# Routing of the first expert layer, moved from a stage of its own into the steps of the first attention

### What does this kernel compute?

```python
# h: [8, 512, 192]; first layer's attention with 12 heads, then the first expert layer
h = embedding(x)
h = h + attention0(layernorm(h))          # causal, rotary, per sequence
xn = layernorm(h)
# first expert layer: gate, top 2 of 8 experts
logits = gelu(xn @ w1 + b1) @ w2 + b2
routing = softmax(logits); topv, topi = top_k(routing, 2)
sparse = one_hot(topi) * topv; sparse = sparse / (sum(sparse) + 1e-8)
z = gelu(xn @ down_w[e] + down_b[e]); expert_out = z @ up_w[e]
h = h + layernorm(xn + sum_e(expert_out * sparse)) * gamma + beta
h = h + attention1(layernorm(h))          # 12 heads of 64
h = h + experts1(layernorm(h))            # top 2 of 8, width 768
```

### What was edited?

A new function `routing` holds the same arithmetic for one sequence of 4 tiles, cut into pieces that are called at steps 67 to 103 after a sequence's start, on all engines, in the first attention's loop; the routing of a sequence thus runs beside the attention of the next ones. The experts' row counts are carried from one sequence to the next (`seen`). As the first tile of each expert is not known before the end, each sequence's slot list is built for 256 columns (8 experts x 32 tiles), with one-hot marks in float32r, and summed in SBUF. `conclude`, behind the attention, computes each expert's first tile and picks the 71 columns with a matmul. The normalized rows are written by ScalarE and sent to memory for each sequence at its step 91. The routing tiles take SBUF space: the first attention keeps the probabilities of 6 heads and not of 8, and the second those of 6 blocks and not of 8, with finer waits. The second expert layer still uses `route` and `assign`.

```diff
+def routing(nc, ctx, tag, hid, const, w, first_layer, scratch, table, pipe):
+    T, E = TILES, EXPERTS
...
+    def take_stats(dve, q, ts):
+        for k in range(2):
+            wait_taken(dve, ("O", (q, k)))
+        for t in ts:
+            nc.vector.bn_stats(stats[:, t, :], hid[:, q * T + t, :]).then_inc(s["stats_done"], 1)
+    def moments(dve, q):
+        if q:
+            dve.wait_ge(s["rstd_done"], 4 * q)
+        for t in range(T):
+            dve.wait_ge(s["stats_done"], q * T + t + 1)
+            nc.vector.bn_aggr(mv[:, t, :], stats[:, t, :]).then_inc(s["moments_done"], 1)
+    def root(pool, q):
+        pool.wait_ge(s["moments_done"], T * (q + 1))
+        if q:
+            pool.wait_ge(s["rows_done"], T * q)
+        nc.gpsimd.tensor_scalar(rstd[:, 0, :], mv[:, :, 1], LN_EPS, None, ALU.add).then_inc(s["rstd_done"], 1)
+        pool.wait_ge(s["rstd_done"], 4 * q + 1)
+        nc.gpsimd.tensor_tensor(rstd[:, 0, :], rstd[:, 0, :], const["neg_half"][:, 0:T], ALU.pow
+                                ).then_inc(s["rstd_done"], 1)
...
+    def normalize(act, q, ts):
+        act.wait_ge(s["rstd_done"], 4 * (q + 1))
+        if q:
+            wait_filled(act, ("RX", (q - 1, 1)))
+            act.wait_ge(s["sent"], 16 * q)
+        for t in ts:
+            nc.scalar.activation(rows[:, t, 0:DIM], hid[:, q * T + t, :], ACT.Identity, bias=rstd[:, 1, t:t + 1],
+                                 scale=rstd[:, 0, t:t + 1]).then_inc(s["rows_done"], 1)
+    def turn(pe, q, half, o):
+        pe.wait_ge(s["rows_done"], T * (q + 1))
+        part = slice(0, CA) if half == 0 else slice(CA, DIM)
+        for t in range(T):
+            ins = nc.tensor.transpose(o[0:part.stop - part.start, t * P:(t + 1) * P], rows[:, t, part],
+                                      const["ident"][:, :])
+        return ins
+    def copy_a(act, q):
+        use = ("RX", (q, 0))
+        wait_filled(act, use)
+        if q:
+            wait_filled(act, ("RN", (q - 1, 1)))
+        nc.scalar.copy(xTa, bank(use)).then_inc(taken(use), 1)
...
+    def gate(pe, q, o):
+        for half in range(2):
+            wait_taken(pe, ("RX", (q, half)))
+        nc.tensor.matmul(o[0:GATE_HID, :], w["gate_a"][:, :], xTa, start=True, stop=False)
+        return nc.tensor.matmul(o[0:GATE_HID, :], w["gate_b"][:, :], xTb, start=False, stop=True)
+    def open_gate(act, q):
+        use = ("RG", q)
+        wait_filled(act, use)
+        if q:
+            wait_filled(act, ("RL", q - 1))
+        nc.scalar.activation(gT[0:GATE_HID, :], bank(use)[0:GATE_HID, :], ACT.Gelu,
+                             bias=w["gate_bias"][:, 0:1]).then_inc(taken(use), 1)
+    def logits(pe, q, o):
...
+        for t in range(T):
+            tok, lg = slice(t * P, (t + 1) * P), o[:, t * E:(t + 1) * E]
+            if first_layer:
+                ins = nc.tensor.matmul(lg, gT[:, tok], w["gate2"][:, :], start=True, stop=True)
+        return ins
+    def shift(dve, q):
+        use = ("RL", q)
+        wait_filled(dve, use)
+        lg = bank(use)[:, 0:T * E].rearrange("p (t e) -> p t e", t=T)
+        chain(dve, nc.vector.tensor_reduce(top[:, :], lg, AX, ALU.max))
+        nc.vector.tensor_tensor(e[:, :, :], lg, top[:, :].unsqueeze(2).broadcast_to(wide),
+                                ALU.subtract).then_inc(taken(use), 1)
+    def exponential(act, q):
+        wait_taken(act, ("RL", q))
+        nc.scalar.activation(e[:, :, :], e[:, :, :], ACT.Exp).then_inc(s["exp_done"], 1)
+    def choose(dve, q):
+        dve.wait_ge(s["exp_done"], q + 1)
+        chain(dve, nc.vector.tensor_reduce(norm[:, :], e[:, :, :], AX, ALU.add))
+        chain(dve, nc.vector.reciprocal(norm[:, :], norm[:, :]))
+        chain(dve, nc.vector.tensor_tensor(e[:, :, :], e[:, :, :], norm[:, :].unsqueeze(2).broadcast_to(wide),
+                                           ALU.mult))
+        for t in range(T):
+            ins = nc.vector.max(best[:, t, :], e[:, t, :])
+        chain(dve, ins)
+        for t in range(T):
+            ins = nc.vector.max_index(where[:, t, :], best[:, t, :], e[:, t, :])
+        chain(dve, ins)
+    def mark(dve, q):
+        chain(dve, nc.vector.tensor_copy(wheref[:, :, :], where[:, :, :]))
+        if q:
+            wait_filled(dve, ("RC", q - 1))
+        for k in range(2):
+            ins = nc.vector.tensor_tensor(picked[:, k], const["places"][:, 0:1, :].broadcast_to(wide),
+                                          wheref[:, :, k:k + 1].broadcast_to(wide), ALU.is_equal)
+        chain(dve, ins)
+        nc.vector.tensor_tensor(both[:, :, :], picked[:, 0], picked[:, 1], ALU.add).then_inc(s["marked"], 1)
+    def weigh(dve, q):
+        chain(dve, nc.vector.tensor_tensor(norm[:, :], best[:, :, 0], best[:, :, 1], ALU.add))
+        if first_layer:
+            chain(dve, nc.vector.tensor_scalar(norm[:, :], norm[:, :], 1e-8, None, ALU.add))
+        chain(dve, nc.vector.reciprocal(norm[:, :], norm[:, :]))
...
+    def send(sp, q):
+        sp.wait_ge(s["weighed"], q + 1)
+        part = slice(q * T, (q + 1) * T)
+        view = scratch["src"][0:BATCH * SEQ, :].rearrange("(t p) c -> p t c", p=P)
+        sp.dma_start(view[:, part, :], rows[:, :, :]).then_inc(s["sent"], 16)
...
+    def count(pe, q, o):
+        pe.wait_ge(s["marked"], q + 1)
+        marks = both[:, :, :].rearrange("p t e -> p (t e)")
+        nc.tensor.matmul(o[:, 0:T * E], const["before"][:, :], marks, start=True, stop=True)
+        return nc.tensor.matmul(o[:, T * E:2 * T * E], const["ones"][:, :], marks, start=True, stop=True)
+    def place(dve, q):
+        use = ("RC", q)
+        wait_filled(dve, use)
+        ahead = bank(use)[:, 0:T * E].rearrange("p (t e) -> p t e", t=T)
+        total = bank(use)[:, T * E:2 * T * E].rearrange("p (t e) -> p t e", t=T)
+        chain(dve, nc.vector.tensor_copy(seen[:, 0, :], seen[:, T, :]))
+        for t in range(T):
+            chain(dve, nc.vector.tensor_tensor(seen[:, t + 1, :], seen[:, t, :], total[:, t, :], ALU.add))
+        nc.vector.tensor_tensor(both[:, :, :], ahead, seen[:, 0:T, :], ALU.add).then_inc(taken(use), 1)
+        wait_taken(dve, use)
+        ins = nc.vector.tensor_tensor(picked[:, :], picked[:, :],
+                                      both[:, :, :].unsqueeze(1).broadcast_to([P, 2, T, E]), ALU.mult)
+        chain(dve, ins)
+        chain(dve, nc.vector.tensor_reduce(rank[:, :, :], picked[:, :], AX, ALU.add))
+    def split_rank(dve, q):
+        if first_layer:
+            part = slice(q * T, (q + 1) * T)
+            nc.vector.tensor_copy(table["rank"][:, :, part], rank[:, :, :])
+            for k in range(2):
+                nc.vector.tensor_copy(table["expert"][:, k, part], wheref[:, :, k])
+        chain(dve, nc.vector.tensor_scalar(tile[:, :, :], rank[:, :, :], 1.0 / P, -(P - 1) / (2 * P),
+                                           ALU.mult, ALU.add))
...
+        chain(dve, nc.vector.scalar_tensor_tensor(rank[:, :, :], tile[:, :, :], -float(P), rank[:, :, :],
+                                                  ALU.mult, ALU.add))
+        for k in range(2):
+            ins = nc.vector.scalar_tensor_tensor(tile[:, k, :], wheref[:, :, k], float(BATCH * T), tile[:, k, :],
+                                                 ALU.mult, ALU.add)
+        ins.then_inc(s["ranked"], 1)
+        dve.wait_ge(s["ranked"], q + 1)
+    def make_ranks(dve, q, k):
+        if k:
+            wait_filled(dve, ("RN", (q, 0)))
+        else:
+            wait_filled(dve, ("RL", q))
+        nc.vector.tensor_tensor(rank_mark[:, :, :], const["iota"][:, 0:P].unsqueeze(1).broadcast_to([P, T, P]),
+                                rank[:, k, :].unsqueeze(2).broadcast_to([P, T, P]), ALU.is_equal
+                                ).then_inc(s["rank_made"], 1)
+    def make_columns(dve, q, k):
+        for t in range(T):
+            nc.vector.tensor_scalar(column_mark[:, t, :], const["iota"][:, :], tile[:, k, t:t + 1],
+                                    const["token"][:, t:t + 1], ALU.is_equal, ALU.mult).then_inc(s["column_made"], 1)
+    def number(pe, q, k, o):
+        n = 2 * q + k
+        pe.wait_ge(s["rank_made"], n + 1)
+        pe.wait_ge(s["column_made"], T * (n + 1))
+        for t in range(T):
+            ins = nc.tensor.matmul(o[:, 0:2 * P], rank_mark[:, t, :], column_mark[:, t, :], start=(t == 0),
+                                   stop=(t == T - 1))
+        return ins
+    def collect(dve, q, k):
+        use = ("RN", (q, k))
+        wait_filled(dve, use)
+        got, total = bank(use)[:, 0:2 * P], table["order"][:, :]
+        chain(dve, nc.vector.tensor_scalar(later[:, :], got, 0.0, float(q * SEQ), ALU.is_gt, ALU.mult))
+        chain(dve, nc.vector.tensor_tensor(later[:, :], got, later[:, :], ALU.add))
+        nc.vector.tensor_tensor(total, total, later[:, :], ALU.add).then_inc(taken(use), 1)
+        wait_taken(dve, use)
...
+        book(b + 76, "RX", (q, 0))
+        book(b + 77, "RX", (q, 1))
+        book(b + 80, "RG", q)
```

(148 more changed lines are left out.)

146 lines of the change are left out of this document (120 added, 26 removed).

### What does the profiler show before the change?

One profiled execution on the slowest core, in us unless ns is written; L12 is line 12 of the kernel. 1 busy time (PEld: TensorE's weight loads), 2 busy tenths in 40 slices (PEclk: granted clock), 3 DMA queues, 4 the chain that ended last, 5 costly groups with the idle time before them and its releaser, 6 DMA issues. The chain is left out here.

```text
span 2276.0 us, 32655 instructions
## 1 busy us (share of the span) xinstructions
PE 1871.2 (82%) x10332; PEld 1316.5 (58%) x10332; DVE 1352.6 (59%) x3222; ACT 763.1 (34%) x1465; POOL 996.6 (44%) x744
## 2 busy tenths in 40 slices
PE   0488888896558893799999999999984479999995
PEld 0366666674346683455555655556544367777774
DVE  3455555562365764588888889887663444444442
ACT  0034444453212431354444445444430002222221
POOL 7422222210124343577576675755441044444442
PEclk9889999998657997799999999999996559999998
DMA  3122221221212221000000000000004212222222
GB/s 99 28 57 43 43 43 42 44 44 55 71 57 61 75 91 61 25 4 22 15 8 19 5 22 12 11 1 1 1 1 208 92 33 36 37 39 38 38 38 74
DMA packets 68578, 96.25 MB, mean 42 GB/s; under 512 B 12893, under 2 KB 53250, under 8 KB 67267
## 3 DMA queue, kind: packets, MB, share of 16 engines
q1 hardware_dynamic: 46004, 63.35, 9.7%
q0 software_dynamic: 21648, 30.69, 6.5%
q10 hardware_dynamic: 768, 0.20, 0.0%
HBM read 51.19 MB, written 26.87 MB: 34 GB/s over the span
## 5 line engine op out<-in xcount | busy, mean ns | idle before, releaser
L304 DVE CUSTOM_DVE_ANT_0 a_junk<-a_scores,attn0.causal_wide 128x128 f32<-128x128 f32 (+3 forms) x384 | 180.9, 488 | 192.4 <-PE a_scores L576 191.5
L912 POOL TENSOR_TENSOR c_sums<-c_sums,c_probs 128x1024 f32<-128x1024 f32 x96 | 229.5, 2391 | 118.1 <-ACT c_probs L969 115.8
L969 ACT ACTIVATE c_probs<-c_turned 128x1024 f32<-128x1024 f32 x192 | 197.0, 1026 | 226.1 <-PE c_turned L1112 226.1
L746 DVE TENSOR_REDUCE c_nmax<-c_scores 128x2 f32<-128x1024 f32 x192 | 230.4, 1200 | 68.1 <-PE c_scores L1098 66.4
L428 ACT ACTIVATE a_probs<-a_turned 128x512 f32<-128x512 f32 (+3 forms) x384 | 162.6, 441 | 209.1 <-PE a_turned L590 203.3
L1545 POOL DMA_INDIRECT ffn_acc<-ffn_y,ffn_order x71 | 112.6, 1586 | 195.5 <-ACT ffn_y L1643 189.6
L1536 POOL DMA_INDIRECT ffn_x<-ffn_src,ffn_order x142 | 137.7, 970 | 128.6 <-DVE ffn_weight L1598 85.8
L772 DVE RECIPROCAL c_den<-c_den 128x128 f32<-128x128 f32 x192 | 179.4, 939 | 13.1 <-ACT c_den L1007 12.9
L1136 PE MATMUL c_y_ps<-c_probs,c_v 128*64 128x512 f32 x768 | 183.5, 598 | 0.2 <-ACT c_y L1009 0.2
L912 POOL TENSOR_TENSOR c_sums<-c_probs 128x1024 f32<-128x1024 f32 x48 | 113.9, 2373 | 127.2 <-ACT c_probs L969 127.1
L1577 DVE COPY ffn_mxTa<-ffn_mxT_ps 128x128 f32<-128x128 f32 x142 | 41.2, 290 | 215.1 <-PE ffn_mxT_ps L1664 215.1
(11 more groups left out here) (290 smaller groups left out, 4383.0 us busy)
## 6 DMA issues: line engine op xcount, KB each, us to landing
ffn_y<-ffn_y SPq DMA_DIRECT2D x71, 96.0 KB
ffn_src<-ffn_xn_all SPq DMA_DIRECT2D x16, 392.0 KB, 5.5
a_k_stack<-a_hi SPq DMA_DIRECT2D x48, 128.0 KB, 3.1
a_q_stack<-a_hi SPq DMA_DIRECT2D x96, 64.0 KB, 2.8
ffn1.up<-in_L_up SPq DMA_DIRECT2D x1, 4608.0 KB, 27.8
a_k_stack<-a_lo SPq DMA_DIRECT2D x24, 128.0 KB, 3.1
a_q_stack<-a_lo SPq DMA_DIRECT2D x48, 64.0 KB, 2.2
c_z<-ffn_src SPq DMA_DIRECT2D x8, 384.0 KB, 3.2
```

The costliest lines, as they stand in the source:

```text
L304: nc.vector.tensor_tensor_reduce(junk[:, m % 2, 0:(q + 1) * P], rows_ps[:, m % 2, 0:(q + 1) * P], w["causal_wide"][:, (T - 1 - q) * P:T * ...
L746: nc.vector.tensor_reduce(nmax[:, u % 2, t:t + T + 1:T], rows_ps[:, :, :], AX, ALU.max).then_inc(s["max_done"], 1)
L912: nc.gpsimd.tensor_tensor(total, before, probs[:, u % 2, j, :, :], ALU.add).then_inc(s["summed"], 1)
L969: nc.scalar.activation(probs[:, u % 2, j, :, :], cols_ps[:, :, :], ACT.Exp, scale=D1 ** -0.5).then_inc(s["exp_done"], 1)
```

### How long did it take before?

| | |
|---|---|
| time, median of 3 runs | 2276.26 us (2275.71 to 2280.39) |
| the profiled execution | 2277.82 us, span 2276.0 us |
| TensorE (PE) busy | 1871.2 us, 82% |
| VectorE (DVE) busy | 1352.6 us, 59% |
| ScalarE (ACT) busy | 763.1 us, 34% |
| GpSimd (POOL) busy | 996.6 us, 44% |
| mean granted clock of TensorE | 0.908 |

### What happened to the run time?

The edit cost 2.7% of the run time.

The changed kernel takes 2336.99 us (median of 4 runs, 2335.61 to 2346.65) against 2275.99 us: 61 us slower, ratio 1.0273, 95% interval 1.0242 to 1.0303.

What follows compares the result with a forecast made beforehand. The prediction took the 142.5 us routing stretch as wholly on the path and TensorE as nearly full in the attention. It summed 2276 - 85 + 38 + 2 = 2231 us, range 2206 to 2260.

Steps and rivals of the forecast that it cites:

- what the overlapped attention loses: First attention's loop: the added routing costs 5 to 6 us for each of seven overlapping sequences, 38 us.
- What stays behind the attention: Last residual to first expert matmul: one sequence's routing and the conclusion stay, 57 of 142.5 us, so 85 us leave.
- up to the logits: Behind the last residual: half a routing pass with its statistics and root, 14 us.
- VectorE's chain: Behind the last residual: the chain of VectorE steps at an eighth of the width, 12 us.
- the two rounds of marks and matmuls: Behind the last residual: two rounds of marks and matmuls for the last sequence, 7 us.
- the conclusion, the weights and the gather: Before the first expert matmul: about twenty short VectorE steps 12 us, block edges and gather 8, mostly hidden expert weights 4.
- The set-up: Set-up for the moved routing: costs 2 us.
- The smaller probability buffers: Both attentions: the buffers free their blocks before TensorE's order needs them, so they cost nothing.
- TensorE's own work: First attention: transposes, gate, logits, counts and slot list add some 4 us a sequence; most shows, as TensorE is nearly full.
- VectorE's lumps overrun its spare time by a little: First attention: 12 us of VectorE work a sequence, in 1 to 2 us lumps over thirteen steps, slightly exceeds its spare time.
- The rival for a slower kernel: First attention: routing waits stall three engines in order; VectorE's and ScalarE's work shows, 12 to 14 us a sequence, 2288 us; chance of slower 0.06.

### Why was the prediction wrong?

The prediction was 2231 us, faster by 45; the kernel came out at 2337, slower by 61. The signs of the large terms were right, and one of them was a quarter of its size: what the overlapped attention loses, 38 us said and 140 measured.

**The main cause.** The overlapped attention lost 140 us, and the stretch behind it gained 86. The loss comes in the main from VectorE's routing work, which TensorE has to wait for: with that work away from six sequences and TensorE's reads of it put some steps later, the kernel took 2256 us, 81 less than the change. Per sequence (means of four in the middle, from residual to residual; time at 1.2 GHz is worked out from the granted clock c, with the two levels of 1.2 and 2.4 GHz, as 2 (1 - c) of the length):

| kernel | length us | TensorE busy | idle | at 1.2 GHz | median us |
|---|---|---|---|---|---|
| before | 56.91 | 49.4 | 7.5 | 7 | 2276 |
| the change | 76.08 | 61.5 | 14.6 | 23 | 2337 |
| same work, TensorE's fills 4 to 5 steps behind VectorE's work | 70.66 | 61.2 | 9.5 | 22 | 2298 |
| change without VectorE's routing in six sequences | 67.38 | 59.4 | 8.0 | 17 | 2289 |
| without it and with the later fills | 61.74 | 55.6 | 6.1 | 10 | 2256 |
| without it and without most of TensorE's routing | 60.53 | 52.2 | 8.4 | 10 | 2251 |

A fill is a group of matmuls that TensorE writes to one PSUM bank at a booked step. Four of the rows tell the two causes apart. VectorE's routing work, from the choice of the experts to the slot list, costs a sequence 8.7 us with the change's bookings and 8.9 with the later ones; the close bookings cost 5.4 us with that work and 5.6 without it (the later ones also spread VectorE's pieces over 28 steps and not 15). The kernels without VectorE's work leave the routing of six sequences out. Together they are 14.3 of the 19.2 us that a sequence became longer. The other 4.8 stay with the routing work of TensorE and ScalarE and what is left of the lower clock.

Seen from TensorE, of the 19.2 us 7.1 are idle time and 12.1 busy time. With VectorE's routing away and the fills later, the busy time falls from 61.5 to 55.6 us with all the matmuls still there, so about 6 us of it were old and new matmuls at the lower clock; the other 6 are the routing's own matmuls and what is left of the lower clock. A rough split of the loss is thus one third waits, one third clock and one third work. The clock isn't a matter of the waits at the fills alone: with these gone and VectorE's work kept, the time at 1.2 GHz was still 22 us.

**What stays behind the attention: 57 us said, 56.7 measured.** The sum is right, in part by luck, as its terms erred both ways: up to the logits 14 us were said and 15.5 measured, for VectorE's chain 12 and 7.5, for the two rounds of marks and matmuls 7 and 9.4, for the conclusion, the weights and the gather 24 and 24.3. The set-up was said to cost 2 us; up to the first sequence's end 0.4 is lost. The smaller probability buffers were said to cost nothing; alone they measured 0.9995 (0.9986 to 1.0005).

**TensorE's own work: 4 us a sequence said.** At the granted clock of the kernel before, a sequence without VectorE's part and with the later fills had 5.2 us more busy time and 3.9 more length. Right. (The sequence itself was taken as 62 us, from the start of the attention; one in the middle is 56.9. No term hangs on it.)

**"VectorE's lumps overrun its spare time by a little": the step that failed.** The work itself was near (12 us said, 14.3 measured). But its price was set at 1 to 2 us a sequence by comparing it with VectorE's spare time, as if TensorE could run on meanwhile. It measured 8.7 us by its removal, and the close bookings 5.4 more. TensorE's program is one sequence of instructions, and no later matmul ran in the 2.5 us in which the counts waited for their marks. The change puts the slot list's matmuls one and two steps after the column marks, and the counts two steps after the marks. VectorE reaches its routing piece of a step only behind the row maximum that is issued in that step, which needs scores of TensorE, so the two engines take turns there: 2.5, 2.1, 1.3 and 1.6 us of waits in one sequence. The kernel with the same instructions and later fills took 2297.8 us, 39 less. That run also shows what later fills can't do: TensorE then waits for the row maxima that stand behind the routing in VectorE's queue (19.7 us in four sequences, 6.7 in the change). VectorE is busy for 46 of 70.7 us there, and for 2.1 to 2.8 of each 3 us where the counts are made.

**The clock was left out of the sum.** The rows read before the prediction had a granted clock of 0.93 in the attention and 0.50 in a stretch in which TensorE was idle. A pipeline mostly at 2.4 GHz was priced as if it stayed so. In the change TensorE was busy 2.0 and 1.3 of 3 us as the clock fell. Without VectorE's routing, fills that waited 2.2 us a sequence in all, never more than 1.1 at once, went with 17 us at 1.2 GHz; with them moved it was 10 us, and a sequence was 5.6 us shorter. The Trainium skill, in "TensorE: Matmul & The Clock Gate", section "A second HAM failure mode: psum-queue depth-cycling", tells of a kernel whose short idle times between groups of matmuls let the clock swing between its two levels; this case's traces agree, with 17 us against 10, but the same short waits with 7 transposes in place of the routing's 32 matmuls went with 10 us too. What the clock alone costs can be estimated, as sequences of one and the same kernel differ in it: 75.0 us with 21 at 1.2 GHz against 79.2 with 30 in the change, 65.2 with 10 against 68.1 with 19 without VectorE's work, 69.1 with 17 against 71.2 with 24 with the later fills. A microsecond at 1.2 GHz thus went with 0.3 to 0.5 us of length, and the change's 16 us more of it with some 4 to 7 of its 19. No run held the clock up and kept the waits.

**The rival for a slower kernel was the right one, in part.** It had the waits in order stall all engines, so that all of VectorE's and ScalarE's work shows, 95 us and 2288 us in the end, at 6 in 100. The cost was higher still, 140 us. By the prediction's own sizes (12 us of VectorE, 6 of ScalarE, 4 of TensorE) all of the work would have been 22 us a sequence and not 12 to 14, and 20 were lost; that this is near is partly luck, as the lower clock makes up a part of it. ScalarE's table loads had no share: without them the same sequence took 75.01 us, with them 75.05. The rest of ScalarE's and GpSimd's routing work was not taken away in any run; with VectorE's and most of TensorE's away a sequence was 3.6 us longer than before, which bounds it.

### What carries over to other kernels?

Work that is moved from a stage of its own into a pipeline is priced by where the bottleneck's queue meets it, not by the helper's spare time: for every new instruction of the full engine, count the steps between it and the helper's work that it reads, and whether that work stands behind something that itself needs the full engine. Book such reads several steps later, and keep long runs of helper work away from what the pipeline asks of the same engine. Add the clock to the sum: a new hole in TensorE's work can cost more behind it than the hole (here 2.2 us of waits a sequence, and 5.6 us of length). The Trainium skill, in "Perfetto Trace Analysis", section "Optimization Strategy", says that interleaving stretches with different limits may help; here it cost 2.7%, and with VectorE's part left out of six sequences and the fills spaced the kernel was 1% faster than before. That kernel doesn't compute the routing; no run shows a complete one that gains.

### What did the runs show of the hardware?

The clock of TensorE fell where no single wait was long: with waits of 0.4 to 1.1 us and TensorE busy 2.19 of 3 us, it went to 1.2 GHz for about 7 us, in three of four sequences of the kernel without VectorE's routing work; the fourth had the same waits and stayed at 2.4 GHz. Without these waits it stayed at 2.4 GHz there through the same matmuls, with 2.66 of 3 us busy, in four of four. With the waits but 7 transposes in place of 32 matmuls it stayed there too, with 2.19 of 3 us busy, in three of four. Which of the two brings it down isn't shown.

Ten executions of one kernel differed by 16 us (2280.1 to 2296.1) with their mean granted clock (0.906 to 0.895). The table loads, 1.28 us each and two a sequence, cost nothing that can be told from noise (2335.9 against 2337.0 us).
